# Idle products on TensorE at 21 places of the tail instead of six, in a two-layer attention and fp4 feed-forward kernel

## The chip, the cores and the metric

The kernel runs on all 8 cores of one Trainium2 chip, with no exchange between them. The metric is the device time of the slowest core, in microseconds (us), the median over several runs. The profile is of one execution; its rows carry times from the start of a core's span.

## What is computed

The input is `hidden`, 2 sequences of 2048 tokens of 256 columns, in float32. Cut to what matters:

```python
x = hidden
# attention branch, two layers, RMS norm ahead of each
a = layernorm(x)
a = a + global_latent_attn(rmsnorm(a, norm1_w), ...)   # 16 heads of 16, 4 key heads, rank 64, causal
a = a + local_gqa_attn(rmsnorm(a, norm2_w), ...)       # the same heads, causal, window 64
x = x + layernorm(a)
# feed-forward branch, width 704, every operand rounded to fp4 in blocks of 16
z = layernorm(x)
h = silu(fp4_linear(z, w_gate)) * fp4_linear(z, w_up)
x = x + layernorm(fp4_linear(h, w_down))
```

`fp4_linear` rounds both operands (the largest magnitude of each 16 numbers, divided by 6, is the scale) and multiplies them. So each token tile goes through a rounding on VectorE and GpSimd, a turn by TensorE, a product, and again.

## The kernel before, in words

Each core owns four tiles of 128 tokens, two in each of two chunks of one sequence, and one more tile of halo tokens. It keeps everything in SBUF. The global attention is done in bursts: `scores(n)` (L655) writes the scores of four key heads into PSUM banks, `exps(n)` on ScalarE (L982) takes their exponentials, `sums(m)` (L723) multiplies these with the values into bank 6, called `acc`. VectorE takes a finished chain of sums out of `acc` and counts up `acc_free`; there are 20 chains, and the last two belong to the local attention of the second chunk.

The tail is the part after about 180 us. There the last two of the four tiles pass the second attention layer while the first two are in the feed-forward branch. TensorE's steps in it, each for a tile or a part of it, are:

- `output` (L846), the output product of the local attention, 4 records a tile; VectorE adds it (`x2`, L1350), and the layer norms follow as short steps that alternate between VectorE and ScalarE (`root0`, `x3`, `root1`, `z`), then the rounding of `z`.
- `turn_z` (L856), the turn of the rounded tile; ScalarE copies it out (`zT_copy`, L1052).
- `gate_up` (L873), in 12 parts: the first two tiles in four quarters each, all in bank 7, so each waits until VectorE's `hid` (L1395, L1397) has freed the bank of the one before; the last two tiles in two halves each, in two banks each. ScalarE's `gate` (L1060, L1062, L1064) takes the exponential, logarithm and exponential of each part.
- `turn_h` (L892), the turn of the rounded hidden tile, in two parts a tile, copied out by ScalarE (`hT_copies`, L1072, L1075, L1079, L1080).
- `down` (L904), the last product, 12 records a tile, that of the last tile in two calls (`down(3)`, `down(4)`) of 6 each; ScalarE and VectorE (`root2f`, L1041, L1043, L1045, and `y`, L1417) finish the tile and SyncE stores it.

VectorE's rounding steps are L219 to L229; the subtraction and scaling that end a rounding (L237, L238) are GpSimd's, except for the last tile, where VectorE does them.

A float32 product of the matmul instruction shows as two records. `keep_busy(count, bank)` (L556 to L559) writes `count` products of the constant matrix `averages` (128 x 128, all 1/256) into a PSUM bank and nobody reads them. It is called at five fixed places of the first part of the kernel, and in the tail by `busy(m)` (L908), for which two lists stand in the file: `BUSY` (L334) with the count and the value of `acc_free` that is waited for, and the entry `busy` of `PLAN` (L175) with the place.

The order of every engine comes from `PLAN`: for each kind of step it has a list of numbers, one for each call, and `planned` (L206) sorts all the calls of an engine by them and writes them out once, at build time. The numbers are only sort keys; nothing on the chip waits for a time. An entry such as 189.269 stands just ahead of 189.27, which is `turn2(4)`. `busy` sorts among TensorE's steps alone. All engines run their instructions in order, and wait for each other through counting semaphores.

Of the kernel before, what the change touches and what calls it, by code (L numbers as in the profile page):

```python
# [171 lines left out]
    dequantise_zv=(218.34,),  # L172
    dequantise_hv=(235.39,),
    last_chunk=(239.48,),
    busy=(189.269, 213.309, 219.919, 221.059, 229.399, 234.389),  # L175
)


# [27 lines left out]
def planned(*steps):  # L206

    todo = [(PLAN[name][n], step, n) for name, step, count in steps for n in range(count)]
    for _, step, n in sorted(todo, key=lambda x: x[0]):
        step(n)  # L210
# [120 lines left out]

BUSY = [(8, 19), (3, 20), (6, 20), (2, 20), (7, 20), (4, 20)]  # L334


def build(nc, t, out):
# [8 lines left out]
    with ctx:  # L346
# [199 lines left out]
        def tensor(pe):  # L546
# [361 lines left out]
            def busy(m):  # L908
                count, taken_ = BUSY[m]
                pe.wait_ge(acc_free, taken_)  # L910
                keep_busy(count, 6)

            planned(("busy", busy, len(BUSY)), ("fold", fold, 2), ("qkv", qkv, BT), ("turn", turn, BT), ("kv", kv, 4), ("turn_past", turn_past, 4),
                    ("scores", scores, NB), ("sums", sums, len(SUMS)),
# [818 lines left out]
```

How the kernel before makes its waits and increments, by code:

```python
    def link(self, ins):  # L194
        self.eng.wait_ge(self.sem, self.count(ins))
# [1 line left out]
    def wait(self, n=None):  # L197
        self.eng.wait_ge(self.sem, self.n if n is None else n)
# [2 lines left out]
def after(eng, sem, value):  # L201
    if value > 0:
        eng.wait_ge(sem, value)
# [343 lines left out]
            def shared_bank(step, n):  # L547
                step, n = SHARED[SHARED.index((step, n)) - 1]
                pe.wait_ge(*{
                    "kv": (past["qkv_out"], n + 1), "turn_past": (past["k_out"], 2 * n + 2),
                    "wo": (x1_done, n + 1), "turn_x1": (tx_out, n + 1), "qkv2": (own2["qkv_out"], n + 1), "turn2": (own2["k_out"], 2 * n + 2),
                    "output": (f["x2_done"], n + 1), "turn_z": (f["zT_out"], n + 1), "gate_up": (f["hid_done"], n + 1),
                    "turn_h": (f["hT_out"], n // 2 * 3 + n % 2 * 2 + 1), "down": (f["final_done"], n + 1)}[step])
# [6 lines left out]
            def fold(n):  # L561
                if n == 0:
                    pe.wait_ge(cleared, 1)
                    keep_busy(8, 4)
                    pe.wait_ge(centring_done, DC)
                    pe.wait_ge(down_in, 16)
                    for k in range(DC):
                        last = pe.matmul(PS[0:LAT, 6, 0:D], down[:, k, :], centring[:, k, :], start=(k == 0), stop=(k == DC - 1))
                    last.then_inc(fold_mm, 1)
                    pe.wait_ge(wq_in, 16)
                    for c in range(DC):
                        for k in range(DC):
# [840 lines left out]
            def y_step(i):  # L1414
                v.wait_ge(frs_done[2], i + 1)
```

## Time and profile before

| what | us |
|---|---|
| median of 3 runs | 255.44 |
| lowest and highest of them | 254.09, 267.01 |
| the profiled execution, its own time | 254.36 |
| its span on the slowest core (core 0) | 252.8 |
| TensorE busy with matmuls, core 0 | 213.8 (85% of the span) |
| VectorE, ScalarE, GpSimd busy, core 0 | 176.4, 152.2, 106.4 |

The span runs from the first to the last instruction of a core; what lies around it is in the execution's own time. Busy time of matmuls is that of a pipeline, so neighbouring records overlap. In the rows, PEclk and the clock of a window are the share of TensorE's 2.4 GHz that was granted: 1.00 is 2.4 GHz and 0.50 is 1.2 GHz.

### The profile page before, as it was taken

The numbers are of one execution on the slowest core, as the hardware profiler recorded it, in microseconds if no ns is written. First come the engines' busy times: TensorE is split into PE (matmuls) and PEld (weight loads), VectorE is DVE, ScalarE is ACT, GpSimd is POOL, SyncE is SP. The second block draws the span as 40 slices with busy tenths as digits, with TensorE's granted clock in tenths as the row PEclk, the third lists the DMA queues.
The fourth block names the chain that finished last, engine by engine and source line by source line (L and its number), as shares of the span: only waits on it lengthen the run. The fifth ranks groups of instructions, "written<-read, shape, count | busy, mean of one in ns | idle before, by whom it ended". The sixth has DMA issues, their size and how long they took to land.

```text
span 252.8 us, 6246 instructions; the slowest of 8 cores (249.9 to 252.8 us)
## 1 busy us (share of the span) xinstructions
PE 213.8 (85%) x2030; PEld 122.0 (48%) x2030; DVE 176.4 (70%) x414; ACT 152.2 (60%) x279; POOL 106.4 (42%) x126
## 2 busy tenths in 40 slices
PE   6698789999876878999999899988997846989773
PEld 5456545646332334665543355443464333667552
DVE  3337888775999877789896854555676777458850
ACT  2118446885666776777898657988656626144331
POOL 3058562573899660355486102111321181423710
PEclk9959999999999999999999999999999999799998
DMA  5999203700000000000000000000000000000001
GB/s 121 269 331 307 80 0 117 241 1 3 0 3 0 3 1 4 0 5 0 3 3 3 0 4 3 0 3 1 3 0 1 3 1 0 0 23 0 1 23 41
DMA packets 4783, 10.10 MB, mean 40 GB/s; under 512 B 464, under 2 KB 2448, under 8 KB 4624
## 3 DMA queue, kind: packets, MB, share of 16 engines
q1 hardware_dynamic: 4336, 9.19, 11.8%
q10 hardware_dynamic: 416, 0.52, 0.9%
q8 instruction: 17, 0.28, 0.4%
q14 instruction: 14, 0.11, 0.1%
HBM read 9.18 MB, written 0.52 MB: 38 GB/s over the span
## 4 chain that ended last, share of the span: by engine, by line
PE 51%; issue 13%; DVE 12%; ACT 12%; POOL 6%; DMA 3%; SPq 1%; ACTq 1%; DVEq 1%; POOLq 0%
PE PS L655 16%; PE PS L723 11%; PE PS L904 5%; PE PS L873 5%; ACT probs L982 5%; PE PS L590 3%; DMA xb<-in_xb 3%; PE PS L820 2%; POOL ARENA L237 2%; PE PS L800 2%; PE PS L611 2%; PE PS L846 2%; POOL x L1486 2%; ACT ARENA L1041 1%; DVE SH L1212 1%
## 5 line engine op out<-in xcount | busy, mean ns | idle before, releaser
L982 ACT ACTIVATE probs<-PS 128x1024 f32<-128x1024 f32 (+1 forms) x104 | 97.3, 987 | 32.9 <-PE PS L655 32.4
L723 PE MATMUL PS<-probs,vals 128*32 128x512 f32 (+3 forms) x496 | 55.1, 532 | 6.1 <-DVE SB L1212 3.7
L237 POOL TENSOR_TENSOR ARENA<-ARENA 128x544 f32<-128x544 f32 (+3 forms) x30 | 38.1, 1269 | 48.3 <-DVE ARENA L229 46.0
L873 PE MATMUL PS<-ffT,ARENA 128*128 128x352 f32 x64 | 21.5, 470 | 3.9 <-DVE ARENA L1397 3.3
L655 PE MATMUL PS<-q,kpast 32*128 32x256 f32 (+1 forms) x384 | 23.0, 360 | 1.6 <-ACT probs L982 1.2
L723 PEld LDWEIGHTS PS<-probs,vals 128*32 128x32 f32 (+1 forms) x496 | 11.2, 107 | 24.4 <-issue 22.6
L655 PEld LDWEIGHTS PS<-q,kpast 32*128 32x128 f32 x384 | 16.0, 184 | 12.1 <-issue 11.9
L655 PE MATMUL PS<-qsel,kpast 32*128 32x256 f32 (+1 forms) x288 | 17.3, 360 | 2.8 <-ACT probs L982 2.7
L655 PEld LDWEIGHTS PS<-qsel,kpast 32*128 32x128 f32 x288 | 12.0, 184 | 14.3 <-issue 14.2
L559 PE MATMUL PS<-averages 128*128 128x128 f32 x114 | 16.5, 298 | 1.4 <-POOL eps L1460 1.4
L238 POOL TENSOR_TENSOR ARENA<-ARENA 128x544 f32<-128x544 f32 (+3 forms) x15 | 16.6, 1108 | 2.1
L873 PEld LDWEIGHTS PS<-ffT,ARENA 128*128 128x128 f32 x64 | 11.3, 189 | 12.0 <-issue 7.3
L559 PEld LDWEIGHTS PS<-averages 128*128 128x128 f32 x114 | 15.4, 211 | 2.8 <-issue 2.2
L904 PE MATMUL PS<-ffT,ARENA 128*128 128x256 f32 (+1 forms) x48 | 13.8, 436 | 2.3 <-ACT ARENA L1080 2.3
L225 DVE SCALAR_TENSOR_TENSOR ARENA<-ARENA 128x544 f32<-128x544 f32 (+3 forms) x17 | 13.6, 799 | 0.9
L219 DVE TENSOR_REDUCE ARENA<-ARENA 128x34 f32<-128x544 f32 (+3 forms) x17 | 11.0, 645 | 3.1 <-PE PS L611 2.3
L904 PEld LDWEIGHTS PS<-ffT,ARENA 128*128 128x128 f32 (+1 forms) x48 | 9.5, 213 | 5.6 <-issue 4.3
L1060 ACT ACTIVATE ARENA<-PS 128x176 f32<-128x176 f32 (+1 forms) x12 | 4.4, 363 | 12.7 <-PE PS L873 12.7
L1541 POOL TENSOR_SCALAR small<-small 128x1 f32<-128x1 f32 x5 | 1.0, 204 | 26.0 <-ACT unit L987 25.9
L590 PE MATMUL PS<-w,ARENA 128*128 128x384 f32 x20 | 9.4, 644 | 2.8 <-DVE w L1109 2.8
L1547 POOL TENSOR_TENSOR rot<-rot,rot_s 128x320 f32<-128x320 f32 x5 | 4.3, 862 | 16.6 <-DVE rot_s L522 16.6
L519 DVE TENSOR_TENSOR rot<-qkv_s,rope 128x320 f32<-128x320 f32 x10 | 4.9, 490 | 7.7 <-ACT qkv_s L935 4.1
(153 smaller groups left out, 378.8 us busy)
## 6 DMA issues: line engine op xcount, KB each, us to landing
ARENA<-in_xkT SPq DMA_DIRECT2D x3, 512.0 KB, 11.3
ARENA<-in_xk SPq DMA_DIRECT2D x3, 512.0 KB, 12.0
ARENA<-in_w_gu SPq DMA_DIRECT2D x1, 1408.0 KB, 8.1
ARENA<-in_w_dn SPq DMA_DIRECT2D x1, 768.0 KB, 9.9
xb<-in_xb SPq DMA_DIRECT2D x1, 640.0 KB, 7.4
out<-xb SPq DMA_DIRECT2D x4, 128.0 KB, 1.7
w<-in_l_wqkv SPq DMA_DIRECT2D x1, 384.0 KB, 12.4
w<-in_g_wq ACTq DMA_DIRECT2D x1, 256.0 KB, 3.9
```

The lines of the kernel that those rows point to most:

```text
L219: return v.tensor_reduce(s[:, 0, 0:nb], blocks(src), AXIS_X, ALU.max, apply_absolute_value=True)
L225: return v.scalar_tensor_tensor(out=blocks(x), in0=blocks(src), scalar=PRED, in1=s[:, 2, 0:nb].unsqueeze(2).to_broadcast([P, nb, FB]), op0 ...
L237: return eng.tensor_tensor(x, m, x, ALU.subtract)
L238: return eng.tensor_tensor(blocks(dst), blocks(x), s[:, 1, 0:nb].unsqueeze(2).to_broadcast([P, nb, FB]), ALU.mult)
L559: pe.matmul(PS[:, bank, 0:P], averages[:], averages[:], start=True, stop=True)
L590: last = pe.matmul(PS[:, QKV_BANK[i], 0:QKVC], xbT[:, i, k, :], w1[:, k, :], start=(k == 0), stop=(k == DC - 1))
L611: last = pe.matmul(PS[:, PAST_BANK, P * j:P * j + P], xkT[:, k, P * (lo + j):P * (lo + j + 1)], w1[:, k, D:QKVC], start=(k == 0), stop=(k ...
L655: mm = lambda dst, lhs, rhs, start, stop=True: pe.matmul(dst, lhs, rhs, start=start, stop=stop, skip_group_check=True)
L723: return pe.matmul(dst, lhs, rhs, start=start, stop=stop, skip_group_check=True)
L873: last = pe.matmul(PS[:, bank, 0:2 * QUARTER], zT[i % 2][:, k, :], wgu[:, k, 2 * QUARTER * q:2 * QUARTER * (q + 1)], start=(k == 0), stop= ...
L904: last = pe.matmul(PS[:, DOWN_BANK[i], 0:D], fhT[i % 2][0:fw, k, :], wdn[0:fw, k, :], start=(k == 0), stop=(k == len(FC) - 1))
L982: act.activation(probs[:, n % PBUFS, 2 * side:2 * side + 2, 0:w], PS[:, b:b + 2, 0:w], ACT.Exp, scale=SCALE).then_inc(exp_done, 1)
```

## The change

Only the two lists of `busy` change. Six places with 30 products (8, 3, 6, 2, 7, 4) become 21 places with 62. The six old places are kept, the third of them with 8 products in place of 6. The fifteen new ones have two products each. No other step moves: the order of the real work on each engine is the same.

```diff
--- before.py
+++ after.py
@@ -172,7 +172,8 @@
     dequantise_zv=(218.34,),
     dequantise_hv=(235.39,),
     last_chunk=(239.48,),
-    busy=(189.269, 213.309, 219.919, 221.059, 229.399, 234.389),
+    busy=(184.429, 185.499, 189.269, 190.119, 194.409, 203.139, 204.169, 205.529, 206.749, 209.579, 213.309, 215.749, 219.919,
+        221.059, 223.469, 224.439, 229.399, 231.819, 234.389, 236.809, 240.269),
 )
 
 
@@ -331,7 +332,8 @@
 
 
 
-BUSY = [(8, 19), (3, 20), (6, 20), (2, 20), (7, 20), (4, 20)]
+BUSY = [(2, 19), (2, 19), (8, 19), (2, 19), (2, 19), (2, 20), (2, 20), (2, 20), (2, 20), (2, 20), (3, 20), (2, 20), (8, 20), (2, 20),
+        (2, 20), (2, 20), (7, 20), (2, 20), (4, 20), (2, 20), (2, 20)]
 
 
 def build(nc, t, out):
```

The new places, by the step that follows each on TensorE: `output(2)`, `gate_up(2)`, [old, 8: `turn2(4)`], `gate_up(3)`, `gate_up(4)`, `turn_z(2)`, `output(3)`, `gate_up(7)`, `gate_up(8)`, `turn_h(0)`, [old, 3: `down(0)`], `gate_up(9)`, [old, 6 now 8: `turn_z(3)`], [old, 2: `gate_up(10)`], `turn_h(2)`, `gate_up(11)`, [old, 7: `down(1)`], `turn_h(4)`, [old, 4: `down(2)`], `turn_h(6)`, `down(4)`. The steps between them on TensorE are, from `output(2)` on: `gate_up(2)`, `turn2(4)`, `gate_up(3)`, `scores(50)`, `gate_up(4)`, `scores(51)`, `sums(52)`, `gate_up(5)`, `sums(53)`, `gate_up(6)`, `turn_z(2)`, `output(3)`, `gate_up(7)`, `gate_up(8)`, `turn_h(0)`, `turn_h(1)`, `down(0)`, `gate_up(9)`, `turn_z(3)`, `gate_up(10)`, `turn_h(2)`, `gate_up(11)`, `turn_h(3)`, `down(1)`, `turn_h(4)`, `turn_h(5)`, `down(2)`, `turn_h(6)`, `turn_h(7)`, `down(3)`, `down(4)`.

The first five places wait for `acc_free` to be 19, the others for 20, which are the evictions of the last but one and the last chain of sums.

## Rows read from the trace of the kernel before

**Rows 1.** The head of the page: span and instructions.

```profile
span 252.8 us, 6246 instructions; the slowest of 8 cores (249.9 to 252.8 us)
```

**Rows 2.** The page, part 4: shares of the chain that ended last, by engine.

```profile
PE 51%; issue 13%; DVE 12%; ACT 12%; POOL 6%; DMA 3%; SPq 1%; ACTq 1%; DVEq 1%; POOLq 0%
```

**Rows 3.** Idle products, timeline, core 0: start, us, engine, line, operation, count [idle <-releaser].

```profile
188.70 1.95 PE L559 MATMUL PS<-averages 128*128 128x128 f32 x16
...
225.79 0.61 PE L559 MATMUL PS<-averages 128*128 128x128 f32 x4
```

**Rows 4.** Windows, core 0, then core 2: busy (count) per engine, clock, DMA.

```profile
213.30:216.70 3.40, 1.20 (x9) 1.06 (x10) 3.19 (x10) 2.09 (x5) 0.00 (x0) 1.00 0.00 0
216.70:220.10 3.40, 3.40 (x9) 2.69 (x10) 1.40 (x4) 0.00 (x0) 2.04 (x2) 0.50 0.00 0
...
201.70:208.50 6.80, 6.03 (x14) 3.69 (x13) 3.97 (x9) 1.77 (x6) 4.50 (x3) 0.50 0.00 1
```

**Rows 5.** Timeline of core 0, around gate_up(2).

```profile
186.24 1.08 PE L846 MATMUL PS<-wo,mix 128*128 128x256 f32 x4
...
186.96 0.34 DVE L1397 TENSOR_TENSOR ARENA<-ARENA,PS 128x176 f32<-128x176 f32 x1
...
187.44 1.42 PE L873 MATMUL PS<-ffT,ARENA 128*128 128x352 f32 x4
...
188.96 0.32 ACT L1060 ACTIVATE ARENA<-PS 128x176 f32<-128x176 f32 x1 [1.37 <-PE PS L873]
```

**Rows 6.** Timeline of core 0, gate_up(3), its gate, gate_up(4).

```profile
192.15 1.42 PE L873 MATMUL PS<-ffT,ARENA 128*128 128x352 f32 x4
...
194.20 0.30 ACT L1060 ACTIVATE ARENA<-PS 128x176 f32<-128x176 f32 x1
...
196.48 1.42 PE L873 MATMUL PS<-ffT,ARENA 128*128 128x352 f32 x4 [1.17 <-DVE ARENA L1397]
```

**Rows 7.** Timeline of core 0, output(3) to down(0).

```profile
207.22 1.10 PE L846 MATMUL PS<-wo,mix 128*128 128x256 f32 x4 [1.61 <-DVE mix L1239]
...
208.16 3.71 PE L873 MATMUL PS<-ffT,ARENA 128*128 128x352 f32 x12
...
212.46 0.63 PE L892 MATMUL PS<-first,ARENA 128*128 128x128 f32 x4 [0.59 <-DVE ARENA L1397]
...
212.82 0.46 ACT L1060 ACTIVATE ARENA<-PS 128x352 f32<-128x352 f32 x1
...
214.37 0.57 ACT L1075 COPY ARENA<-PS 128x512 f32<-128x512 f32 x1
...
215.08 0.41 PE L892 MATMUL PS<-first,ARENA 128*128 128x128 f32 x2 [1.99 <-ACT ARENA L1075]
...
216.58 4.71 PE L904 MATMUL PS<-ffT,ARENA 128*128 128x256 f32 x12 [0.43 <-ACT ARENA L1080]
```

**Rows 8.** Timeline of core 4, down(0) to turn_z(3).

```profile
214.44 3.02 PE L904 MATMUL PS<-ffT,ARENA 128*128 128x256 f32 x12 [0.43 <-ACT ARENA L1080]
...
219.46 1.39 POOL L238 TENSOR_TENSOR ARENA<-ARENA 128x704 f32<-128x704 f32 x1
...
219.62 1.37 DVE L229 TENSOR_SCALAR ARENA<-ARENA 128x256 f32<-128x256 f32 x1
...
222.79 0.41 PE L856 MATMUL PS<-first,ARENA 128*128 128x128 f32 x2 [1.43 <-DVE ARENA L238]
```

**Rows 9.** Timeline of core 0, the same VectorE step and turn_z(3).

```profile
223.45 0.29 DVE L229 TENSOR_SCALAR ARENA<-ARENA 128x256 f32<-128x256 f32 x1
...
225.55 0.41 PE L856 MATMUL PS<-first,ARENA 128*128 128x128 f32 x2 [0.35 <-DVE ARENA L238]
```

**Rows 10.** Timeline of core 0, gate_up(11), its gate, down(3) and down(4).

```profile
229.76 2.53 PE L873 MATMUL PS<-ffT,ARENA 128*128 128x352 f32 x8
...
232.45 0.47 ACT L1060 ACTIVATE ARENA<-PS 128x352 f32<-128x352 f32 x1 [0.69 <-PE PS L873]
...
245.85 3.04 PE L904 MATMUL PS<-ffT,ARENA 128*128 128x256 f32 x12
```

## The prediction

> **What bounds the kernel now.** I read the head of the page first (span of the slowest core and of all), then the chain that ended last, then the order of time in the tail with what idle time waited for, and last the granted clock by stretch. The cores end within 3 us of each other [rows 1], so whatever the change does to each of them counts. The chain is half TensorE and 13% issue [rows 2]: it runs through TensorE where products stand back to back, and elsewhere through short handovers between VectorE, ScalarE and TensorE. The change touches only the last 70 us, so each of the 21 places is one question: does TensorE reach it early, and wait, or does it come there late?
>
> An idle product is two matmul records. Sixteen records take 1.95 us and four take 0.61 [rows 3]; the difference over 12 records is 0.112 us a record, so what stands behind a pair starts 4 x 0.112 = 0.45 us later when TensorE is what it waits for. A product is 0.224 us. The new list has 62 products for 30, so 32 more: 7.2 us of TensorE, if all of it were in the way.
>
> At 2.4 GHz a record of this kind costs that; in this tail the clock falls to 1.2 GHz once on core 0 (0.50 from 216.7 to 220.1, after a stretch in which TensorE was busy 1.20 of 3.40 us), and on core 2 for twice as long, 201.7 to 208.5 [rows 4]. The products are there against these falls, so what a fall costs is the other half of the sum.
>
> **The change part by part.** The two pairs in front of `output(2)` and `gate_up(2)`. The four records of an `output` take 0.94 us to the next group (207.22 to 208.16 in rows 7); from 186.24 TensorE is therefore free at 187.18, and `gate_up(2)` starts at 187.44, 0.14 after VectorE's L1397 frees its bank [rows 5]. Slack 0.26, new work 0.90: late by 0.64. ScalarE then had been idle (1.37 before L1060, which follows at once), and `root2(4)`, `unit_q2`, `turn2(4)` and the third tile's z-chain stand behind that gate on ScalarE and VectorE. Nothing takes it back: what `turn2(4)` waits for is on that same chain. Taken: **+0.64**; bounds 0 and 0.90.
>
> The eight products ahead of `turn2(4)` stay, and so does the wait behind them. The pair ahead of `gate_up(3)` makes it 0.45 later still; it ended at 192.15 + 1.42 = 193.57 and ScalarE took it at 194.20, behind `root1(2)`: slack 0.63. `gate_up(4)` has 1.17 of idle time ahead of it, on VectorE [rows 6], and this pair and its own, 0.90, go into that. Cost 0; if that cover were gone, 0.45 each.
>
> The five pairs from `turn_z(2)` to `turn_h(0)`. `output(3)` waits 1.61 for the mix of its heads; two pairs, 0.90, fit. The pairs ahead of `gate_up(7)` and `gate_up(8)` stand where TensorE runs on: 0.90. `gate_up(8)` ends at 208.16 + 3.71 = 211.87 and ScalarE takes it at 212.82, behind other work, so 0.95 of slack: just hidden. `turn_h(0)` had 0.59 of idle time ahead and gets 0.90 + 0.45, so 0.76 late; it ended at 212.46 + 0.63 = 213.09 and its copy began at 214.37, so hidden by 1.28 [rows 7]. Taken: **0**; bounds 0 and 0.45 (the cover is thin in one place).
>
> The fall before `down(0)`. The five pairs lie in the stretch that was thin: TensorE now works until about 213.3 instead of 211.87, adds a pair, and the wait of 1.99 before `turn_h(1)` remains. I take the fall to be gone more often than not. `down(0)` took 4.71 us at the low clock on core 0 and 3.02 on core 4 [rows 7, 8], as long as the same 12 records take at the end of core 0 (3.04) [rows 10]: 1.69. But little of it arrives. From the start of `down(0)` to `turn_z(3)` core 0 needs 225.55 - 216.58 = 8.97 and core 4 222.79 - 214.44 = 8.35, so 0.62 [rows 7 to 9]. The reason is in the same rows: on core 4 VectorE's L229 comes 5.18 us after the start of `down(0)`, against 6.87 on core 0, falls on GpSimd's L238 (219.46 to 220.85), and takes 1.37 us, against 0.29 on core 0. Taken: **-0.62**; bounds -1.69 and 0. The Trainium skill (SBUF — State Buffer, "SBUF: two separate sides") says the pair of ports that VectorE and GpSimd share is an exclusive lock held for the whole instruction; by that rule the stall comes back whenever the two meet, and core 4's row agrees (1.37 beside 0.29); the sum would be the same.
>
> `gate_up(9)` gets a pair ahead and the filler before `turn_z(3)` grows from 6 products to 8: 0.90 again. With the fall gone TensorE waits 1.43 for VectorE there (core 4), so hidden; with it in place only 0.35 is idle (core 0), and 0.55 shows [rows 8, 9].
>
> The pairs ahead of `turn_h(2)` and `gate_up(11)`. From `gate_up(10)` on TensorE runs without a stop until `gate_up(11)` ends at 229.76 + 2.53 = 232.3, and ScalarE has been idle 0.69 when it takes that gate, at 232.45; the copies for `down(1)` stand behind it [rows 10]. All of it is in the way: **+0.90**, bounds 0.45 and 0.90.
>
> The pairs ahead of `turn_h(4)` and `turn_h(6)`: their copies stand behind three steps of ScalarE for the factor of the tile before, which start only when that `down` ends; 0.45 fits. 0, at most 0.45 each. The last pair stands between `down(3)` and `down(4)`, which TensorE ran as one group of 12 records in 3.04 us [rows 10], and only the closing factor and the store follow: **+0.45**, bounds 0 and 0.45. The filler of 3, 2, 7 and 4 products is as it was. The waits for `acc_free` are met long before: the last eviction of that bank is over when TensorE is still in `gate_up(6)`.
>
> Sum: 0.64 + 0 - 0.62 + 0.90 + 0.45 = +1.37. The profiled execution took 254.36 (span 252.8 and 1.6 around it), so 255.7 by its own measure. The median of the runs shown is 255.44, 1.08 above that execution; from there it would be 256.8. I take the middle, **256.2**.
>
> **The rivals.** *The clock still falls* (20%). The pairs don't fill the stretch, or it falls at another moment: core 2 lost it near 202 [rows 4], and no product was added between `gate_up(4)` and `turn_z(2)`. For it: the wait of 1.99 stays. Then 0.64 + 0.55 + 0.90 + 0.45 = +2.54 and 256.9 to 258.0; 257.5. The Trainium skill (TensorE: Matmul & The Clock Gate, "Part 4: PE-mode transpose") says transposes don't count as activity for the clock in the same way as products; by that rule the stretch, mostly `turn_h` and its waits, would look idle in spite of a pair and this rival would be the likelier one. No row here parts the two kinds.
>
> *The clock's gain arrives whole* (15%), which ends on the other side. If VectorE's L229 misses GpSimd's L238, since the two are moved by different amounts, core 0 gets 1.69 back: 0.64 - 1.69 + 0.90 + 0.45 = +0.30. Cores like core 2 gain besides, since pairs at the low clock make TensorE busy without a break and the second low stretch can go. 254.7, below the median of before. It decides from 0.3 us of missed stall on (254.36 + 1.37 - 0.3 is the median of before). Against it: both instructions follow the same VectorE queue, whose order and distances are kept up to `down(0)`.
>
> *The products themselves are in the way* (4%). If TensorE were late at nearly all places, 32 x 0.224 = +7.2 and 261.5; over 2% (5.1 us) from 23 exposed products on. TensorE's share of the chain speaks for it, the waits of 1.17, 1.61, 1.99 and 1.43 us against it. The other 6% are mixtures.
>
> **How the numbers follow.** The forecast has 55%, its own range 255.0 to 257.5. To hold 8 in 10 I go down to 253.9, a little under the third case, and up to 258.6, above the second; the runs of before that lie closest are already 1.35 apart. A measurement of this kernel tells about 2% from no change, which is 5.1 us. Faster by that has 1%, since it would need more than all the falls give; slower has 5%: the third rival and a bit of the mixtures. Within 2%: 94%.
>
> **What would show it.** Right: the windows before and after `down(0)` at clock 1.00 and `down(0)` near 3.0 us on most cores; L229 of 256 columns near 1.4 us behind it; `gate_up(2)` starting some 0.6 later after `qkv2(4)`; the start of `turn_z(3)` to the start of `gate_up(11)` 0.9 longer; `down(3)` and `down(4)` 0.45 apart; the waits before `output(3)`, `gate_up(4)` and `turn_h(0)` shorter and ended by the same engines. Wrong: `down(0)` still at 4.7, ScalarE waiting for `gate_up(7)` or `gate_up(8)`, or `gate_up(11)` not later.

## The result: slightly slower, and the profile after

The changed kernel takes 256.19 us (median of 9 runs) where before takes 254.28 (median of 9): ratio 1.0077, 95% interval 1.0052 to 1.0101, so 1.96 us slower by the ratio, and within 2%. Executions in which part of the chip ran at a lower clock for most of the span are left out of the ratios here and below, and of the one profile that is of such an execution (the tenth experiment's) the two cores that did so, 2 and 3, are left out.

The page's head of the profile after, and the spans and clocks of its cores:

```profile
span 254.7 us, 6389 instructions; the slowest of 8 cores (251.4 to 254.7 us)
```

```profile
core 0: 252.3 us, clock 0.993
core 1: 251.4 us, clock 1.000
...
core 6: 254.7 us, clock 0.980
core 7: 254.4 us, clock 0.979
```

Line numbers after 175 are larger by one, after 334 by two: L561 is the idle product, L848 `output`, L875 `gate_up`, L906 `down`, L858 `turn_z`, L239 and L230 the steps that were L238 and L229. Core 6, which ended last, in order of time: the places that answer to [rows 5, 7, 9, 10].

```profile
186.07 0.61 PE L561 MATMUL PS<-averages 128*128 128x128 f32 x4
186.52 1.03 PE L848 MATMUL PS<-wo,mix 128*128 128x256 f32 x4
187.38 0.61 PE L561 MATMUL PS<-averages 128*128 128x128 f32 x4
187.83 1.35 PE L875 MATMUL PS<-ffT,ARENA 128*128 128x352 f32 x4
...
207.54 1.10 PE L848 MATMUL PS<-wo,mix 128*128 128x256 f32 x4 [0.72 <-DVE mix L1241]
...
210.55 2.53 PE L875 MATMUL PS<-ffT,ARENA 128*128 128x352 f32 x8
...
213.23 0.46 ACT L1062 ACTIVATE ARENA<-PS 128x352 f32<-128x352 f32 x1
...
215.49 0.41 PE L894 MATMUL PS<-first,ARENA 128*128 128x128 f32 x2 [1.53 <-ACT ARENA L1077]
...
217.00 4.71 PE L906 MATMUL PS<-ffT,ARENA 128*128 128x256 f32 x12 [0.43 <-ACT ARENA L1082]
...
224.56 1.95 PE L561 MATMUL PS<-averages 128*128 128x128 f32 x16
226.34 0.38 PE L858 MATMUL PS<-first,ARENA 128*128 128x128 f32 x2
...
227.50 2.60 PE L875 MATMUL PS<-ffT,ARENA 128*128 128x352 f32 x8 [0.33 <-ACT ARENA L1054]
...
231.27 2.53 PE L875 MATMUL PS<-ffT,ARENA 128*128 128x352 f32 x8
...
233.96 0.46 ACT L1062 ACTIVATE ARENA<-PS 128x352 f32<-128x352 f32 x1 [1.58 <-PE PS L875]
...
247.36 1.03 PE L906 MATMUL PS<-ffT,ARENA 128*128 128x256 f32 x4
...
248.23 0.61 PE L561 MATMUL PS<-averages 128*128 128x128 f32 x4
248.67 2.09 PE L906 MATMUL PS<-ffT,ARENA 128*128 128x256 f32 x8
```

What to see: each pair of products is four records and moves what follows by 0.44 or 0.45. Core 6 and core 0 of before both had the low clock in `down(0)`, so they compare stage by stage:

| stretch | before, core 0 | after, core 6 | more |
|---|---|---|---|
| pair ahead of `output(2)`, and `output(2)` to `gate_up(2)` | 1.20 | 0.45 + 1.31 | 0.56 |
| `gate_up(2)` to `down(0)` | 29.14 | 29.17 | 0.03 |
| `down(0)` to `turn_z(3)` | 8.97 | 9.34 | 0.37 |
| `turn_z(3)` to `gate_up(11)` | 4.21 | 4.93 | 0.72 |
| `gate_up(11)` to `down(3)` | 16.09 | 16.09 | 0.00 |
| `down(3)` to the end of `down(4)` | 3.04 | 3.40 | 0.36 |

Together 2.04 us, which is the whole result (the span grew by 1.9, since core 6 came to this part 0.17 earlier than core 0 of before). The 29 us from `gate_up(2)` to `down(0)` hold seven pairs and lost nothing: the wait before `output(3)` went from 1.61 to 0.72, that before `turn_h(1)` from 1.99 to 1.53.

The clock did change, though not on the core that counted. By the windows from 210 to 222 us of each core, six of eight cores had less than 1.00 there before, three after (0, 6 and 7; 0.86 each). Cores 1 and 6 after, in the 3.4 us ahead of `down(0)` and in the first 3.4 us of it (busy and count of PE, PEld, DVE, ACT, POOL; granted clock; DMA share; GB/s):

```profile
core 1: us, PE busy (x) PEld busy (x) DVE busy (x) ACT busy (x) POOL busy (x), PEclk, DMA share, GB/s
211.30:214.70 3.40, 1.44 (x12) 1.07 (x11) 3.11 (x9) 2.19 (x6) 0.00 (x0) 1.00 0.00 0
214.70:218.10 3.40, 3.40 (x16) 2.53 (x17) 1.50 (x5) 0.28 (x2) 1.93 (x2) 1.00 0.02 5
```

```profile
core 6: us, PE busy (x) PEld busy (x) DVE busy (x) ACT busy (x) POOL busy (x), PEclk, DMA share, GB/s
213.60:217.00 3.40, 1.44 (x12) 1.07 (x11) 3.11 (x9) 2.19 (x6) 0.00 (x0) 1.00 0.00 0
217.00:220.40 3.40, 3.40 (x8) 2.74 (x9) 1.50 (x5) 0.00 (x0) 1.92 (x2) 0.51 0.02 5
```

Ahead of `down(0)` the two cores are alike to the last digit, and only one falls. On all eight cores TensorE was busy 1.44 or 1.45 of these 3.4 us, where it was 1.08 to 1.16 before: the pairs added little there, because they stand ahead of `turn_h(0)` and not in the wait behind it. With that little more the fall came on three cores instead of six; why on these three isn't shown.

A second place matters too. Cores 2, 3 and 5 had one low stretch between 202.6 and 207.1, where before cores 2, 5 and 6 had a double one and core 4 a single one. From `output(2)` to the end cores 1 and 4, with no fall, took 67.2 us; the three that fell in `down(0)` took 68.1, and the three that fell near 203 took 67.9 to 68.2. Cores 6 and 7 ended last because they also came to `output(2)` last (186.52 and 186.29; the others 183.7 to 185.1), which is made ahead of the tail.

The order of time of core 1, which lost no clock, is that of core 4 before [rows 8]:

```profile
214.70 3.02 PE L906 MATMUL PS<-ffT,ARENA 128*128 128x256 f32 x12 [0.43 <-ACT ARENA L1082]
...
219.71 1.38 POOL L239 TENSOR_TENSOR ARENA<-ARENA 128x704 f32<-128x704 f32 x1
...
219.89 1.36 DVE L230 TENSOR_SCALAR ARENA<-ARENA 128x256 f32<-128x256 f32 x1
...
223.04 0.41 PE L858 MATMUL PS<-first,ARENA 128*128 128x128 f32 x2 [0.53 <-DVE ARENA L239]
```

`down(0)` is 1.69 us shorter and `turn_z(3)` comes 8.34 us after its start: VectorE's step of 0.29 us took 1.36 beside GpSimd's. The wait ahead of `turn_z(3)` was 1.43 on core 4 before and is 0.53 here, so the 0.90 us of added products fitted into it.

### The profile page after: what moved, and what is told of

It is laid out like the page before. It is cut to its first block, busy times and chain, and to the rows that moved or that the text cites. A ratio compares the mean times of both kernels' runs of the same rounds, so it can differ in the third digit from the quotient of the medians.

```text
span 254.7 us, 6389 instructions; the slowest of 8 cores (251.4 to 254.7 us)
## 1 busy us (share of the span) xinstructions
PE 220.7 (87%) x2094; PEld 129.9 (51%) x2094; DVE 176.2 (69%) x414; ACT 152.4 (60%) x279; POOL 106.0 (42%) x126
## 4 chain that ended last, share of the span: by engine, by line
PE 53%; issue 12%; ACT 11%; DVE 11%; POOL 7%; DMA 3%; SPq 1%; ACTq 1%; DVEq 0%; POOLq 0%
PE PS L657 16%; PE PS L725 11%; PE PS L875 6%; PE PS L906 5%; ACT probs L984 5%; PE PS L592 3%; DMA xb<-in_xb 3%; PE PS L822 2%; PE PS L561 2%; PE PS L802 2%; POOL ARENA L238 2%; PE PS L613 2%; PE PS L848 2%; POOL x L1488 2%; ACT ARENA L1043 1%
## 5 line engine op out<-in xcount | busy, mean ns | idle before, releaser
L238 POOL TENSOR_TENSOR ARENA<-ARENA 128x544 f32<-128x544 f32 (+3 forms) x30 | 38.0, 1267 | 48.7 <-DVE ARENA L230 46.5
L561 PE MATMUL PS<-averages 128*128 128x128 f32 x178 | 26.5, 292 | 1.4 <-POOL eps L1462 1.4
L561 PEld LDWEIGHTS PS<-averages 128*128 128x128 f32 x178 | 24.3, 204 | 5.3 <-issue 3.5
L875 PE MATMUL PS<-ffT,ARENA 128*128 128x352 f32 x64 | 21.4, 467 | 2.6 <-DVE ARENA L1399 2.3
L239 POOL TENSOR_TENSOR ARENA<-ARENA 128x544 f32<-128x544 f32 (+3 forms) x15 | 16.3, 1089 | 2.2
L875 PEld LDWEIGHTS PS<-ffT,ARENA 128*128 128x128 f32 x64 | 11.2, 190 | 9.4 <-issue 5.1
L906 PE MATMUL PS<-ffT,ARENA 128*128 128x256 f32 (+1 forms) x48 | 13.9, 433 | 1.8 <-ACT ARENA L1082 1.8
L906 PEld LDWEIGHTS PS<-ffT,ARENA 128*128 128x128 f32 (+1 forms) x48 | 9.5, 214 | 4.9 <-issue 3.6
L657 PE MATMUL PS<-packed 64*128 64x256 bf16 (+1 forms) x84 | 7.1, 275 | 3.9 <-ACT probs L984 3.1
```

The costliest lines, as they stand in the source:

```text
L238: return eng.tensor_tensor(x, m, x, ALU.subtract)
L239: return eng.tensor_tensor(blocks(dst), blocks(x), s[:, 1, 0:nb].unsqueeze(2).to_broadcast([P, nb, FB]), ALU.mult)
L561: pe.matmul(PS[:, bank, 0:P], averages[:], averages[:], start=True, stop=True)
L657: mm = lambda dst, lhs, rhs, start, stop=True: pe.matmul(dst, lhs, rhs, start=start, stop=stop, skip_group_check=True)
L875: last = pe.matmul(PS[:, bank, 0:2 * QUARTER], zT[i % 2][:, k, :], wgu[:, k, 2 * QUARTER * q:2 * QUARTER * (q + 1)], start=(k == 0), stop= ...
L906: last = pe.matmul(PS[:, DOWN_BANK[i], 0:D], fhT[i % 2][0:fw, k, :], wdn[0:fw, k, :], start=(k == 0), stop=(k == len(FC) - 1))
```

## The experiments

Twelve kernels, each timed beside the kernel before. My theory was that place decides: an idle product costs its 0.224 us only where TensorE is what the rest waits for, and its use is in the clock alone. The rival: number decides, every product costs something wherever it stands.

**Only the hidden pairs.**

```diff
 BUSY: the six old places, and 2 products each ahead of gate_up(3), gate_up(4), turn_z(2),
+      output(3), gate_up(7), gate_up(8), turn_h(0), turn_h(4), turn_h(6)
```

> The six old places as before, plus only those nine new pairs that stand ahead of a wait of TensorE (gate_up(3), gate_up(4), turn_z(2), output(3), gate_up(7), gate_up(8), turn_h(0), turn_h(4), turn_h(6)): 18 products more. Theory (a product costs its TensorE time only where TensorE is what the rest waits for): the time of before within 0.4 us, with the fall of the clock ahead of down(0) on fewer cores than before. Rival (every product costs, by issue, code or the clock): 18 of 32 products, so 1.1 us or more of the 1.96 us that the change took.

Ratio 1.0019, interval 0.9990 to 1.0048 (median 254.12). Eighteen products more, and no difference that this can tell; 1.1 us (1.0043) is inside the interval's upper part, so this run alone leans to place and doesn't settle it. The second and the eighth do. The fall in `down(0)` came on two cores (5 and 7) for six, as expected; but core 4, with a fast `down(0)`, fell at 225.1 instead and ended last of its profile.

**Only the exposed pairs.**

```diff
 BUSY: the six old places, and
+      2 products each ahead of output(2), gate_up(2), turn_h(2), gate_up(11), down(4)
```

> The six old places as before, plus only the five new pairs that stand where TensorE runs on (output(2), gate_up(2), turn_h(2), gate_up(11), down(4)): 10 products more. Theory: 0.56 + 0.72 + 0.34 = 1.6 us slower than before, nearly the whole change with a third of its products. Rival: 10 of 32, so 0.6 us.

Ratio 1.0072 (1.0044 to 1.0101), 1.8 us. Ten products take nearly all that 32 took. The rival's 0.6 us (1.0024) lies outside the interval.

**No idle product in the tail.**

```diff
-("busy", busy, len(BUSY)), ("fold", fold, 2), ...
+("fold", fold, 2), ...
```

> No idle product in the tail at all; the 30 of before are gone too. Theory: the old ones stand ahead of waits, so taking them away frees nothing on TensorE; the clock falls in more stretches, each worth up to 1.7 us where products stand back to back, so 1 to 3 us slower than before. Rival (products cost everywhere): faster than before.

Ratio 1.0283 (1.0237 to 1.0329), 7.2 us slower: the direction of the theory, and more than twice its upper end. I had priced single falls, and without the 30 products they come in series. The core that ended last:

```profile
core 5: us, PE busy (x) PEld busy (x) DVE busy (x) ACT busy (x) POOL busy (x), PEclk, DMA share, GB/s
...
217.00:221.00 4.00, 4.00 (x12) 2.85 (x10) 1.09 (x4) 0.00 (x0) 2.95 (x2) 0.59 0.00 0
223.00:228.00 5.00, 2.54 (x8) 1.34 (x7) 3.83 (x9) 1.83 (x4) 0.00 (x0) 0.91 0.08 26
...
238.00:245.00 7.00, 5.05 (x17) 3.21 (x17) 4.18 (x11) 2.08 (x7) 2.64 (x3) 0.74 0.07 22
```

The clock is below 1.00 in each of these, and two more low stretches of this core lie near 190 and 203. So the products of before are worth some 7 us, while the 32 more bought nothing on the core that ends last.

**Eight products in the last place.**

```diff
+    busy=(..., 240.269), BUSY=[..., (8, 20)]
```

> Before, plus eight products in one place, between down(3) and down(4), the last work of TensorE. Theory: all of them are in the way, 8 x 0.224 = 1.8 us slower, less a little that ScalarE's last copy hides (two products cost 0.34 of 0.45 in the changed kernel), so 1.5 to 1.8. Rival: a quarter of what the 32 products took, 0.5 us.

Ratio 1.0074 (1.0042 to 1.0107), 1.9 us: about the full price of 1.79, as the theory has it, and outside the rival's 0.5 (1.0020). On core 5:

```profile
244.00 1.03 PE L904 MATMUL PS<-ffT,ARENA 128*128 128x256 f32 x4
244.87 1.95 PE L559 MATMUL PS<-averages 128*128 128x128 f32 x16
246.65 2.09 PE L904 MATMUL PS<-ffT,ARENA 128*128 128x256 f32 x8
```

16 records move the start of `down(4)` by 1.78, and its end by 1.70: it comes 4.74 after the start of `down(3)`, for 3.04 before. With two products it was 0.44 and 0.36, so 0.08 comes back inside `down(4)` both times. Being the same for two products and for eight, it doesn't look like something that hides the products themselves, as expected above. These rows also correct the description ahead of the prediction: `down(3)` has 4 records and `down(4)` has 8, not 6 each.

**Six products ahead of `turn_h(1)`.**

```diff
+    busy=(..., 211.889, ...), BUSY=[..., (6, 20), ...]
```

> Before, plus six products in one place, ahead of turn_h(1), where TensorE waits 1.99 us, in the thin stretch before down(0). 6 x 0.224 = 1.34 us fits into the wait. Theory: on every core the clock stays at 1.00 into down(0), which takes 3.0 us, but turn_z(3) comes only about 0.6 earlier than after a slow down(0), since VectorE's L229 of 256 columns then meets GpSimd's L238 and takes about 1.4 us: 0 to 0.6 us faster than before. Rival (the fall's 1.69 arrives whole): 1.5 us faster.

Ratio 1.0009 (0.9982 to 1.0036). On all eight cores the clock was full into `down(0)`, which took 3.0 us; L229 took 1.32 to 1.36 us, and `turn_z(3)` came 8.31 to 8.34 after. TensorE was now busy 2.27 to 2.44 of the 3.4 us ahead of `down(0)`; core 7:

```profile
213.64:217.04 3.40, 2.28 (x19) 1.96 (x19) 3.18 (x10) 2.16 (x6) 0.00 (x0) 1.00 0.00 0
```

The mechanism is as the theory has it, and the rival, the whole 1.69 at `turn_z(3)`, is excluded. But three cores (0, 4 and 7) now fell at 224.4 to 226.9, where none did before, and core 7 ended last, at 254.2.

**Six products ahead of `gate_up(6)`.** They go into bank 5, because `acc` is still to be read.

```diff
+                if taken_ == 5:
+                    pe.wait_ge(f["x2_done"], 3)
+                    keep_busy(count, 5)
+                    return
```

> Before, plus six products into bank 5 ahead of gate_up(6), where TensorE waits 1.76 us for VectorE. Theory: the fall of the clock near 202 to 205, which four of eight cores had before, is gone; the cores that had two low stretches in a row there gain about 1.1 us, the slowest core as often as not is one without it: 0 to 0.6 faster. Rival (the fall near 202 has nothing to do with TensorE's waits there): it stays on about half of the cores.

Ratio 0.9967 (0.9942 to 0.9991): 0.8 us faster, a little over the range expected. The windows from 190 to 210 us show 1.00 on all eight cores, against four below it before; the rival is out. The fall in `down(0)`, which this filler doesn't reach, was now on all eight cores, for six before.

**Both fillers.**

> Before, plus both fillers: six products ahead of gate_up(6) and six ahead of turn_h(1). Theory: no core has a low stretch between 190 and 245 us, and the cores lie closer together; 0.5 to 1.2 faster than before. Rival (falls only move to other stretches): low stretches elsewhere in the tail and no gain.

Ratio 0.9998 (0.9970 to 1.0026). The expectation of a gain failed, and the rival of falls that move was right in part: six cores had no low stretch from 190 to 245 us, and cores 5 and 6 fell at 224.5 and 224.8. Core 5 (lines behind 908 are larger by four in this kernel, so L1056 is L1052):

```profile
221.10:224.50 3.40, 1.66 (x11) 1.23 (x11) 2.80 (x6) 1.06 (x3) 0.00 (x0) 1.00 0.00 0
224.50:227.90 3.40, 3.40 (x8) 1.88 (x7) 2.87 (x6) 0.00 (x0) 0.00 (x0) 0.50 0.00 0
```

```profile
222.84 0.41 PE L856 MATMUL PS<-first,ARENA 128*128 128x128 f32 x2 [1.42 <-DVE ARENA L238]
223.09 0.61 PE L559 MATMUL PS<-averages 128*128 128x128 f32 x4
224.03 4.30 PE L873 MATMUL PS<-ffT,ARENA 128*128 128x352 f32 x8 [0.33 <-ACT ARENA L1056]
```

A fast `down(0)` opens a wait of 1.42 us ahead of `turn_z(3)`, where VectorE is held up; that stretch is then the thin one, and `gate_up(10)` takes 4.30 us for 2.60. It is more than given back: from `output(2)` to the end this core took 67.5 us, and core 0 of before, with its slow `down(0)`, 66.6. That this stretch is the cause was argued here from the rows; the ninth experiment tests it.

**All places ahead of waits.** The pairs of the first experiment and both fillers.

> The nine new pairs that stand ahead of waits, and both fillers of six: 30 products more than before, nearly as many as the change added, none where TensorE runs on. Theory (place decides, not number): 0 to 1 us faster than before. Rival (number decides): about 1.8 us slower, like the change.

Ratio 0.9979 (0.9954 to 1.0003). Thirty products more than before, two fewer than the change added, and the time is at or under that of before: with the second experiment this settles place against number. The stages say the same without the noise of whole executions: on all eight cores `gate_up(2)` to `down(0)` took 29.25 to 29.28 us with 26 more products in it, for 29.14 on core 0 of before. One core still fell at 224.4.

**Twelve products ahead of `turn_z(3)`,** on top of that.

```diff
-    (6, 20), at 219.919
+    (12, 20), at 219.919
```

> As e8_all_waits, and 12 products instead of 6 ahead of turn_z(3), where TensorE waits 1.43 us once down(0) is fast. In e5, e7 and e8 six of the 24 cores had a fall near 224.5, and each of them took 1.6 us more from output(2) to the end. Theory (a filler removed from one thin stretch must be put into the next): no core falls between 190 and 245 us and all take 65.8 to 66.2 us from output(2) to the end; 0.2 to 0.8 faster than e8. Rival (that fall has another cause): it stays on a quarter of the cores.

Ratio 0.9961 (0.9930 to 0.9992). No core had a low stretch from 190 to 245 us, and from the start of `output(2)` all eight took 65.9 to 66.0 us to the end (66.1 to 67.9 before). For example core 6 (248.8 us) and core 4 (250.7 us), whose `output(2)` started at:

```profile
182.85 1.03 PE L846 MATMUL PS<-wo,mix 128*128 128x256 f32 x4
```

```profile
184.82 1.03 PE L846 MATMUL PS<-wo,mix 128*128 128x256 f32 x4
```

What is left between the cores, 2 us, is made ahead of the tail. Against the kernel before it with 0.9979 the intervals overlap; that it is faster than that one isn't shown. What is shown is that the fall near 224.5, on six of the 24 cores of the three profiles before it, was on none of these eight, nor on the sixteen of the eleventh's and twelfth's, which keep these products.

**Another order on VectorE,** with the products of before.

```diff
-    y=(216.93, 233.15, 237.97, 242.99),
+    y=(217.95, 233.15, 237.97, 242.99),
```

> Before, with one change of VectorE's order and none of the products: L228 and L229 of the last tile's z stand ahead of y(0) instead of behind it. Theory (the gain of a fast down(0) is given back because L229 meets GpSimd's L238): L229 is then done or waiting while down(0) runs, so turn_z(3) comes 6.8 to 7.5 us after the start of down(0) where that is fast, for 8.35, and about 8.2 where it is slow, for 8.97: 0.5 to 1.3 us faster. Rival (the stall is not what holds turn_z(3)): 8.35 and 8.97 stay within 0.3.

Ratio 0.9991 (0.9956 to 1.0026). `turn_z(3)` came 7.87 after a fast `down(0)` (core 4) and 8.36 to 8.45 after a slow one (five cores), 0.5 earlier in both cases. The rival (within 0.3) falls, but so does my size, and a gain in time isn't shown. Core 4:

```profile
217.62 3.53 POOL L237 TENSOR_TENSOR ARENA<-ARENA 128x704 f32<-128x704 f32 x2 [10.10 <-DVE ARENA L229]
217.92 1.57 DVE L228 TENSOR_SCALAR ARENA<-ARENA 128x256 uint32<-128x256 uint32 x1
...
219.60 1.70 DVE L229 TENSOR_SCALAR ARENA<-ARENA 128x256 f32<-128x256 f32 x1
221.22 0.47 DVE L1417 SCALAR_TENSOR_TENSOR xb<-PS,ARENA,xb 128x256 f32<-128x256 f32 x1
221.29 1.39 POOL L238 TENSOR_TENSOR ARENA<-ARENA 128x704 f32<-128x704 f32 x1
221.62 1.87 DVE L237 TENSOR_TENSOR ARENA<-ARENA 128x256 f32<-128x256 f32 x2
```

The steps moved ahead wait for GpSimd's two long ones instead (1.57 and 1.70 us for 0.28 and 0.29), and VectorE's own two L237 take 1.87 for 0.95 beside GpSimd's L238. The meeting was moved, not avoided.

**Four more products ahead of `qkv(0)`,** on top of the ninth.

```diff
                 if i == 0:
-                    keep_busy(2, 4)
+                    keep_busy(6, 4)
```

> As e9_z3, and six products instead of two ahead of qkv(0), where some cores wait nearly 3 us for the folded weights and then run the first projections at 1.2 GHz. Theory (which cores end last is set by that fall, output(2) starting at 185.9 instead of 183.5 on them): no low stretch between 11 and 19 us, the cores closer together, 0.5 to 1.5 us faster than e9. Rival (the products delay the cores whose weights come early, by 4 x 0.224 or twice that): no gain or up to 1 us slower.

Ratio 0.9929 (0.9895 to 0.9964), 1.8 us under before and, with overlapping intervals, perhaps 0.8 under the ninth. No core of its profile had a low stretch that began between 11 and 19 us, but that says nothing, as none of the ninth's profile had one either; and two cores whose clock first came up to 2.4 GHz at 12.8 were no earlier at `output(2)` (185.1). What speaks for the theory is the clock of the core that ended last: in the ninth's eight runs it was 0.976 to 0.985 five times, in the ten runs of this kernel and the next never under 0.990. The theory's gain is likely and not shown.

**All of it.**

> e11_early with the order of e10_y_later. Theory: the gains add, 1.5 to 3 us faster than before, and the fast version of this study. Rival: with L229 out of the way TensorE's fillers ahead of turn_z(3) (12 products, 2.7 us) are late and take it back, so no faster than e11.

Ratio 0.9927 (0.9895 to 0.9960), runs of 251.63 to 253.41. From `output(2)` to the end 65.6 to 65.9 us, so the order is worth 0.3 at most on the cores. `turn_z(3)` came 8.10 after `down(0)` on all eight cores, for 7.9 on core 4 of the tenth: the twelve products ahead of it take a part back, as the rival said, and its ratio is that of the eleventh, so that rival stands. The sum of 1.5 to 3 us was reached at its lower end. Core 0, which ended last, had a low stretch at 15.5 to 18.9 in spite of the early products and came to `output(2)` at 186.19. It is the fastest of the study with the eleventh.

## Why the prediction was right in its number and where it wasn't in its steps

256.2 was forecast, 256.19 measured. That close a hit is luck. Two errors of nearly the same size met: the sum said +1.37 and the ratio says 1.96, 0.6 more, while the base that I took, 254.9, halfway to the median of 255.44, was 0.6 high; over nine runs that median is 254.28, next to the profiled execution's 254.36. The direction and most of the terms held:

- *The two pairs at `gate_up(2)`*, +0.64: 0.56. Behind its pair `output(2)` took 0.86 to the next group, not the 0.94 that I had taken from `output(3)`.
- *The pairs in waits up to `down(0)`*, 0: 0.03, and the first and eighth experiment agree. The thin cover at `gate_up(8)` held: ScalarE took it at 213.23, when it had ended at 213.08.
- *The fall before `down(0)`*, -0.62: this is the step that failed. The price was right on every core that lost the fall (8.34 for 8.97), and the fall did become rarer (six cores to three). Two things were wrong. I took the five pairs to fill the thin stretch, but they left the wait ahead of `turn_h(1)` nearly as it was (1.53 for 1.99), and TensorE was busy 1.44 of the last 3.4 us for 1.08; six products in that wait (fifth experiment) made it 2.27 and more, and only then was no core left with the fall. And the metric is the slowest of eight, while I priced a typical core. Three cores kept the fall, at a cost of 0.9 us from `output(2)` to the end against cores 1 and 4, and the core that ended last was one of them: my own sign of being wrong, `down(0)` still at 4.7, showed on it. So the term was not -0.62 but the +0.55 of the first rival, measured 0.37. It is 0.18 smaller because the idle time in a row counts from the modelled end of the record before, while the next one can start earlier: on core 6 the 16 records ahead of `turn_z(3)` start at 224.56 and are given 1.95, and `turn_z(3)` starts after 1.78. I gave that rival 20% as if one core were drawn; with eight cores it is the likelier.
- *The pairs at `turn_h(2)` and `gate_up(11)`*, +0.90: 0.72. What is missing lies between `turn_z(3)` and `gate_up(10)`, where no product was added: 1.16 us for 1.34. Core 0 of before is one of three that took 1.34 there, the other five took 1.18; against those the pairs cost 0.87, next to the forecast. Why it is 1.34 on some cores isn't shown.
- *The last pair*, +0.45: 0.36; alone, eight products took 1.70 of 1.79.
- *The second rival*, the whole 1.69, didn't occur: in the fifth, seventh, eighth and ninth experiments all 32 cores had the stall of 1.32 to 1.37 us after a fast `down(0)`. In [rows 8] the stalled step ends at 220.99, 0.14 after GpSimd's L238. The Trainium skill's rule of a lock held for the whole instruction (SBUF — State Buffer, "SBUF: two separate sides") fits all of them, and the tenth, where VectorE's steps are held beside GpSimd's L237 instead.
- *The third rival*, +7.2 us, is excluded by the eighth experiment.
- The Trainium skill's rule on transposes (TensorE: Matmul & The Clock Gate, "Part 4: PE-mode transpose") wasn't put to a test of its own. That products among the turns kept the clock up on all cores (fifth experiment) fits it, and fits its opposite as well.

Open: why the first half of the kernel differs by 2 to 3 us from core to core and from run to run. Its low stretches near 12 and 75 us go with a late `output(2)` (185.5 to 186.7 with a double one near 12), but I changed only one place there, and two cores of the eleventh without any came at 185.1. Open too: why, with the same work ahead of `down(0)`, some cores fall and others don't.

## What to carry to other kernels

Ask of each idle product whether the engine comes early or late to that place: ahead of a wait that is longer than itself it is free, and where products stand back to back it costs its full length. Look in the trace for the thinnest stretch ahead of costly products and fill that one, then look again, since the faster stage opens the next. And where the metric is the slowest of eight cores, a fall of the clock that becomes rarer brings little until it is gone on all of them.

## What the runs showed that I had not expected

- The 30 products of before are worth 7.2 us (ratio 1.0283 without them), more than four times what one fall of the clock in `down(0)` lasts beyond its due (1.69), because falls follow each other.
- A faster product can make an elementwise step slower: L229 of 256 columns took 0.29 or 0.30 us after a slow `down(0)` and 1.32 to 1.38 after a fast one, on every core of the profiles in which its place in VectorE's order was the same.
- With that, 1.69 us less in `down(0)` were 0.62 at `turn_z(3)`, and lost again on a core whose clock then fell in `gate_up(10)` (4.30 us for 2.60).
